# The routed weights' entries made in unit 9, the row DMAs dealt over units 10 to 2, and a shorter choice

**Trace summary.** The page is one execution under the profiler, slowest core; times in us unless marked ns, Lnnn a source line. Parts: engine busy times, 40 slices in busy tenths (PEclk is TensorE's granted clock), DMA queues, the critical chain, the costliest instruction groups (busy, mean ns, idle before and its releaser), DMA issues. The chain is left out here.

```text
span 942.9 us, 22512 instructions
## 1 busy us (share of the span) xinstructions
PE 839.1 (89%) x6292; PEld 560.2 (59%) x6292; DVE 733.6 (78%) x1971; ACT 625.2 (66%) x1274; POOL 597.8 (63%) x599
## 2 busy tenths in 40 slices
PE   4499999999999999999999998530999999899996
PEld 1244455544545444544544534320999999899996
DVE  4878989889889889889888888655667776566674
ACT  4397888788788688788788668200665655456653
POOL 4415457478778778778778668667455554465554
PEclk9699999999999999999999999855999999999998
DMA  9664224234334233334323302614553332333340
GB/s 283 148 150 100 63 71 103 66 83 110 99 86 106 84 96 94 104 90 108 95 71 97 104 24 86 191 51 136 130 137 108 107 106 65 104 106 109 98 115 21
DMA packets 93670, 96.79 MB, mean 103 GB/s; under 512 B 18637, under 2 KB 69077, under 8 KB 93552
## 3 DMA queue, kind: packets, MB, share of 16 engines
q1 hardware_dynamic: 81568, 70.36, 29.8%
q0 software_dynamic: 10112, 22.18, 7.2%
q10 hardware_dynamic: 1872, 2.82, 0.9%
HBM read 40.63 MB, written 25.85 MB: 71 GB/s over the span
## 5 line engine op out<-in xcount | busy, mean ns | idle before, releaser
L681 DVE SCALAR_TENSOR_TENSOR probs<-ps_s,cap 128x1024 f32<-128x1024 f32 x256 | 304.8, 1211 | 28.8 <-PE ps_s L424 26.0
L538 ACT ACTIVATE probs<-probs 128x1024 f32<-128x1024 f32 x256 | 260.9, 1053 | 21.1 <-DVE probs L681 20.6
L1312 ACT ACTIVATE hidT<-ps_h,b_now 128x128 f32<-128x128 f32 x560 | 159.7, 368 | 111.6 <-PE ps_h L1272 80.7
L1038 POOL TENSOR_TENSOR ctx_n<-ctx_n,prod 128x512 f32<-128x512 f32 x112 | 145.1, 1296 | 72.3 <-DVE prod L703 71.5
L424 PE MATMUL ps_s<-q_stack,k_stack 128*128 128x512 f32 x512 | 158.7, 431 | 14.7 <-DMA k_stack<-ctx_n 9.3
L1272 PE MATMUL ps_h<-xT,w_now 128*128 128x128 f32 x1120 | 150.6, 278 | 3.7 <-DVE xT L1330 3.7
L1282 PE MATMUL ps_y<-probs,hidT 128*128 x1120 | 150.1, 277 | 0.1
L1272 PEld LDWEIGHTS ps_h<-xT,w_now 128*128 128x128 f32 x1120 | 138.6, 195 | 4.0 <-DVE xT L1330 3.9
L544 ACT ACTIVATE ctx_sb<-ps_c 128x512 f32<-128x512 f32 x128 | 75.7, 591 | 98.0 <-PE ps_c L434 97.5
L434 PE MATMUL ps_c<-probs,v_sb 128*32 128x512 f32 x1024 | 138.1, 612 | 0.0
L1282 PEld LDWEIGHTS ps_y<-probs,hidT 128*128 128x128 f32 x1120 | 137.3, 193 | 1.2 <-issue 0.8
(11 more groups left out here) (169 smaller groups left out, 1041.8 us busy)
## 6 DMA issues: line engine op xcount, KB each, us to landing
q_stack<-part SPq DMA_DIRECT2D x256, 64.0 KB
k_stack<-part SPq DMA_DIRECT2D x224, 64.0 KB, 2.0
rows<-sorted_scratch SPq DMA_DIRECT2D x70, 129.0 KB, 2.1
rows<-sorted_scratch SPq DMA_DIRECT2D x70, 65.0 KB, 2.4
rows<-mid_scratch SPq DMA_DIRECT2D x70, 64.0 KB, 2.0
x_res<-x_dram SPq DMA_DIRECT2D x8, 512.0 KB
x_in<-x_dram SPq DMA_DIRECT2D x7, 512.0 KB, 4.3
probs<-adjT_dram ACTq DMA_DIRECT2D x4, 512.0 KB, 7.9
```

The costliest lines, as they stand in the source:

```text
L538: act.activation(buf, buf, ACT.Exp).then_inc(probs_ready, 1)
L681: dve.scalar_tensor_tensor(out=probs[:, u % RING, 2 * hp:2 * hp + 2, :], in0=ps_s[hp][:, :, :], scalar=-CLIP, in1=c, op0=ALU.max, op1=ALU. ...
L1038: pool.tensor_tensor(dst, dst, prod[:, u % 2, :, :], ALU.add).then_inc(summed, 1)
L1312: act.activation(hidT[:, n % 2, m, :], ps_h[n % 2][m // 2][:, m % 2 * P:m % 2 * P + P], ACT.Gelu, bias=b1_now[:, n % 4, m:m + 1]).then_inc ...
```

**Timings so far.**

| | before |
|---|---|
| time, median of 3 (lowest to highest) | 943.85 us (942.35 to 943.99) |
| profiled execution: its time / its span | 944.76 us / 942.9 us |
| mean granted TensorE clock | 0.954 |
| busy TensorE / DVE / ScalarE / GpSimd | 839.1 / 733.6 / 625.2 / 597.8 us |

**Reference program.**

```python
x = x + gnn(layernorm(x), adj, ...)           # 4 heads; softmax within each chunk of 128 keys
def ffn(x, Wg, bg, W1, b1, W2, b2):           # on layernorm(x)
    gate_logits = xf @ Wg + bg
    top_w, top_i = jax.lax.top_k(gate_logits, 2)
    top_w = softmax(top_w)
    w_dense = sum(one_hot(top_i, 8) * top_w[..., None], axis=1)
    for e in range(8):
        h = gelu(xf @ W1[e] + b1[e])
        out = out + w_dense[:, e:e + 1] * (h @ W2[e] + b2[e])
x = x + ffn(layernorm(x))
```

**Change tried.**

- `LISTING`: rows 0 and 1 in unit 10, one row each in units 11 to 13, two each in units 14 and 15; `LATE_LISTING`: rows 9 and 10 in unit 0, 11 to 13 in unit 1, 14 and 15 in unit 2. The last batch's `LAST_LISTING` stays.
- `entries` runs in unit 9, in the last batch in unit 6 as it did.
- `choose` compares the experts' indices as they are, without a copy in float first.
- The two weights of a token are made by one operation each step, where there were two.

```diff
--- before.py
+++ after.py
@@ -48,8 +48,8 @@
           7: ("k", 0), 8: ("cT", 1), 9: ("wo", 1), 10: ("v", 0), 11: ("k", 1), 12: ("q", 1), 13: ("v", 1),
           14: ("yT", 0), 15: ("yT", 1)}
 
-LISTING = {7: (0,), 8: (1, 2), 9: (3, 4), 10: (5, 6), 14: (7,), 15: (8, 9)}
-LATE_LISTING = {0: (10, 11), 1: (12, 13), 2: (14, 15)}
+LISTING = {10: (0, 1), 11: (2,), 12: (3,), 13: (4,), 14: (5, 6), 15: (7, 8)}
+LATE_LISTING = {0: (9, 10), 1: (11, 12, 13), 2: (14, 15)}
 LAST_LISTING = {7: (0, 1), 8: (2, 3), 9: (4, 5), 10: (6, 7), 11: (8, 9), 12: (10,), 13: (11,), 14: (12, 13), 15: (14, 15)}
 QK_ORDER = ((0, 0), (1, 0), (1, 1), (0, 1))
 NEXT = ("xT", "q", "k", "v")
@@ -106,9 +106,8 @@
         stats_at = {("g", 0): ("g0", slice(0, 4)), ("g", 1): ("gy", slice(0, 4)), ("y", 0): ("gy", slice(4, 8)),
                     ("y", 1): ("y1", slice(0, 4))}
         logit, top, topi = sb("logit", [P, T, EX]), sb("top", [P, T, 8]), sb("topi", [P, T, 8], U32)
-        topf, expert_f = sb("topf", [P, T, 2]), sb("expert_f", [P, T, 2])
-        low_is = [sb(f"low_is{k}", [P, T]) for k in range(2)]
-        part_w, weight_w = [sb(f"part_w{k}", [P, T]) for k in range(2)], sb("weight_w", [P, T])
+        expert_f, low_is = sb("expert_f", [P, T, 2]), sb("low_is", [P, T, 2])
+        part_w, weight_w = sb("part_w", [P, T, 2]), sb("weight_w", [P, T])
         gap, egap = sb("gap", [P, T]), sb("egap", [P, T])
 
         hot = sb("hot", [P, T + 1, 2 * EX], BF16)
@@ -766,13 +765,12 @@
                     ins = dve.max_index(topi[:, t, :], top[:, t, :], logit[:, t, :])
                 step(ins)
                 dve.tensor_tensor(gap[:, :], top[:, :, 1], top[:, :, 0], ALU.subtract).then_inc(gap_ready, 1)
-                step(dve.tensor_copy(topf[:, :, :], topi[:, :, 0:2]))
                 if b >= 1:
                     dve.wait_ge(slots_ready, b)
                 for k, lower_or_higher in enumerate((ALU.min, ALU.max)):
-                    ins = dve.tensor_tensor(expert_f[:, :, k], topf[:, :, 0], topf[:, :, 1], lower_or_higher)
+                    ins = dve.tensor_tensor(expert_f[:, :, k], topi[:, :, 0], topi[:, :, 1], lower_or_higher)
                 for k, order in enumerate((ALU.is_lt, ALU.is_gt)):
-                    ins = dve.tensor_tensor(low_is[k][:, :], topf[:, :, 0], topf[:, :, 1], order)
+                    ins = dve.tensor_tensor(low_is[:, :, k], topi[:, :, 0], topi[:, :, 1], order)
                 step(ins)
                 for k in range(2):
                     ins = dve.tensor_tensor(hot[:, 0:T, k * EX:(k + 1) * EX],
@@ -782,14 +780,12 @@
 
             def entries(b, par):
 
-                first_w, second_w = xy[par][:, :, D + 1], xy[par][:, :, 2 * D + 2]
+                both_w = xy[par][:, :, D + 1:2 * D + 3:D + 1]
                 dve.wait_ge(egap_ready, b + 1)
-                for k in range(2):
-                    dve.tensor_tensor(part_w[k][:, :], egap[:, :], low_is[k][:, :], ALU.max)
+                dve.tensor_tensor(part_w[:, :, :], egap[:, :].unsqueeze(2).to_broadcast([P, T, 2]), low_is[:, :, :], ALU.max)
                 step(dve.tensor_scalar(weight_w[:, :], egap[:, :], 1.0, None, ALU.add))
                 step(dve.reciprocal(weight_w[:, :], weight_w[:, :]))
-                dve.tensor_tensor(first_w, part_w[0][:, :], weight_w[:, :], ALU.mult)
-                dve.tensor_tensor(second_w, part_w[1][:, :], weight_w[:, :], ALU.mult)
+                dve.tensor_tensor(both_w, part_w[:, :, :], weight_w[:, :].unsqueeze(2).to_broadcast([P, T, 2]), ALU.mult)
                 dve.tensor_copy(xy[par][:, :, 2 * D + 3].bitcast(I32), token_no[:, bass.ds(b * T, T)])\
                     .then_inc(listing_ready, 1)
 
@@ -841,7 +837,7 @@
                             choose(b - 2)
                         if s == 5:
                             slots(b - 2, par)
-                        if s == 6:
+                        if s == (6 if b == B - 1 else 9):
                             entries(b - 2, par)
 
             def find_edges(j):
```

**Effect.** Slower: a run takes 2.0% more time than it did.

| | before | changed |
|---|---|---|
| time, median of 4 (lowest to highest) | 943.92 us (942.35 to 949.47) | 963.32 us (961.18 to 964.59) |
| ratio, 95% interval | | 1.0205 (1.0180 to 1.0231) |
| span of the profiled execution | 942.9 us | 960.5 us |
| DVE's waits for the row DMAs, batches 3 to 7 | 1.20, 2.11, 0.70, 0.63, 0 us | 5.53, 5.52, 5.50, 5.49, 0.96 us |
| from the first to the second output sum of a batch (units 3 to 10), batches 3 to 6 | 29.38, 29.37, 29.38, 29.37 us | 29.66, 29.43, 30.84, 29.78 us |

The kernel became 2.05% slower. The page of the changed kernel first: its span, the busy time of DVE and GpSimd, and the granted TensorE clock in 40 slices.

What follows compares the result with a forecast made beforehand. The prediction took DVE, nearly full during attention, and its wait for GpSimd's row DMAs to bound the kernel. 943.85 + 21 (later rows) - 4.5 (saved operations) - 3 (made up later) = 957.5 us, range 944 to 968 us.

Steps and rivals of the forecast that it cites:

- The chain to the wait: Unit 12 to unit 3: GpSimd's last row goes out 4.6 us later, DVE's wait grows to some 5 us; +21 us.
- What was to be won: Six batches: one multiplication less, perhaps the surplus of the first one, some 0.75 us each; together -4.5 us.
- The step behind the wait: After DVE's wait in unit 3: a seventh of the stall is made up in DVE's later waits for TensorE, -3 us.
- The way to the other side: GpSimd and DVE reach unit 12 early, additional rows fit, wait unchanged, saved operations remain: 940 us; faster 0.15.

**Why the prediction was right in direction and short in size.**

**The main cause.** The change makes the kernel slower because it packs all 16 row DMAs of a batch into units 10 to 2, where GpSimd has no time left; the last rows go out about 4.5 us later, and DVE, which must not overwrite their buffer, waits for them at the first output sum of a batch, in unit 3. The waits grew from 4.64 to 23.00 us in all. With the new deal alone, everything else as before, the kernel took 968.68 us against 943.35 us; with the fewer operations alone, 942.56 us; and with 1.9 us of other work taken from GpSimd in the changed kernel (most of the output bias left out) the waits fell from 5.5 to 3.6 to 3.9 us and the time from 963.32 to 955.11 us.

**The chain to the wait held.** The forecast was a last row that goes out 4.6 us later and a wait of some 5 us. The trace shows 4.54 us in batches 5 and 6, counted from the gate sum of unit 1, and waits of 5.5 us in batches 3 to 6; they are a little longer because DVE, with the shorter choice, reaches the sum some 0.3 us earlier. That the wait lies on the path held as well: from the gate sum to the output sum these two batches took 14.7 us, where they took 10.2 us. In total the forecast was 21 us, and the waits grew by 18.4 us. Batches 3 and 4 had already waited 1.20 and 2.11 us before, where 0.65 was assumed for all. Batch 7 was taken at 3 us, and its wait is only 0.96 us, but it paid 2.5 us up to the sum (11.80 against 9.34 us): an operation of its choice, which took 0.17 us before, took 1.77 us beside a late sum of GpSimd.

**The step that failed was the one behind the wait.** The prediction said that a seventh of the stall is made up later, in DVE's waits for TensorE: 3 us back. Instead more was lost there. TensorE stands still for 5.2 us in the wait and then runs at a granted clock of 0.50 (1.2 GHz; 0.50 to 0.66 on average over the 5 us from the output sum on): in batch 5 four score matmuls took 2.06 us instead of 1.17 us. With TensorE given matmuls to do in the wait, nothing else changed, the clock stayed at 1.00 in two batches, and from their first output sum (unit 3) to their second (unit 10) they took 28.3 us, where the changed kernel took 29.66, 29.43, 30.84 and 29.78 us. Against 28.3 us that is 1.4 + 1.1 + 2.5 + 1.5 = 6.5 us lost to the clock. Where the clock stays up, little is made up either: batch 2 of the changed kernel, which has no wait, took 28.61 us, only 0.3 us more. The Trainium skill, "TensorE: Matmul & The Clock Gate", section "What's actually happening", has it that throttled is the default state and that activity releases it. By that rule the trace agrees: 1.00 before the pause, 0.50 behind it.

**What was to be won was sized about rightly, and only partly by the operations.** The forecast was 4.5 us, 0.75 us in each of six batches. From the first to the second output sum a batch that has its clock takes 28.3 us where it took 29.37: 1.06 us less, in five batches 5.3 us. Little of it is that operations are missing: with the operations changed and the entries left in unit 6 this stretch took 29.28 to 29.30 us, and the merged multiplication 834 ns. In unit 9, where GpSimd is idle at that time, it takes 189 ns. The new deal alone did not shorten the stretch either (29.69 us in batch 2 with it and without it; 28.61 us in the changed kernel). So by elimination the move of the entries, which was not run by itself, brings nearly all of the 1.06 us.

**The balance** of the two traced executions. Up to the first output sum batches 2 to 7 took 18.5 us more: 18.4 us of waits and 1.6 us in batch 7's choice, less some 1.5 us that DVE saves ahead of the sums. Behind it batches 3 to 6 lost 6.5 us to the clock, and batches 2 to 6 won 5.3 us. Batch 7 took 2.0 us less there (28.36 against 30.38 us), which is no gain of the change: in the kernel before the clock fell to 0.50 at 552 us, behind a pause of TensorE of 1.46 us, and six of the seven other traces, where it did not fall, have 28.4 to 28.8 us (30.0 us in the seventh, where it fell). With the -0.2 us of the other stretches of attention that makes 17.5 us, of 17.6 us of span. Two more differences cancel: the trace of the kernel before is 1.6 us late at the gate sum of batch 2, where the change does nothing yet (170.55 us; 167.8 to 169.3 us in all other traces), and the changed kernel's expert phase, which the change leaves as it was, took 1.8 us longer (326.7 to 330.0 us in the eight traces).

**Where luck came in.** The forecast of 957.5 us (its terms as written add up to 957.35) is 5.8 us short of the measured 963.32 us. The step behind the wait was off by 9.5 us, +6.5 instead of -3; waits that came 2.6 us below the forecast and batch 7's 2.0 us of clock lost in the kernel before hid part of it.

**The way to the other side** was that GpSimd, free in units 7 to 9, would take up the additional rows. It took up what fitted: its pause before unit 12's sum shrank from 1.56 to 0.31 us. It can't do more, as the rows of a batch can only be sent once their entries are made, now in unit 9.

**What to carry to other kernels.**

When work moves along an engine that runs its program in order, add up that engine's time and its pauses in the stretch that the work is packed into, up to the point where another engine waits for the last piece; the average load (63% of the span here before, 62% after) says nothing of it. A wait that stops the matrix engine can cost more than its own length when the clock falls in it, so look at the granted clock right behind the wait before counting on a catching up. The length of the pause is no measure of that loss: behind pauses of 3.3 to 3.6 us the clock was 0.50 in four batches of four, and behind one of 2.7 to 2.8 us it fell in two of four. And a small operation that costs five times its twin is a hint to look at what the neighbouring engine does at that time.

**What the runs showed that was not expected.**

In these traces small operations of DVE with both inputs in SBUF that met a sum of GpSimd ended only with it. In the kernel before, the multiplication of the entries, 750 ns long (its twin: 161 ns), ends 0.02 to 0.04 us after GpSimd's sum that it overlaps. Timeline of DVE in the kernel before:

```profile
338.01 0.74 DVE L791 TENSOR_TENSOR xy<-part_w,weight_w 128x8 f32<-128x8 f32 x1
338.68 0.16 DVE L792 TENSOR_TENSOR xy<-part_w,weight_w 128x8 f32<-128x8 f32 x1
```

Timeline of GpSimd in the kernel before:

```profile
337.64 1.09 POOL L1055 TENSOR_TENSOR xy<-xy,x_res 128x512 f32<-128x512 f32 x1
```

337.64 + 1.09 is 338.73 us, and the multiplication ends at 338.75 us. In all six batches with this work the overlapped multiplication behaved so, and in the changed kernel, in a unit where GpSimd was idle, the same product took 189 ns. With two additional rows behind unit 12 instead of four, GpSimd's delayed sum met the choice in unit 2, and there two operations of 8 columns took 2.06 us instead of 0.28. The Trainium skill, "SBUF — State Buffer", section "Who interferes with whom", says that a DVE instruction with two SBUF inputs contends with a GpSimd instruction that reads SBUF. By that rule the trace agrees: the multiplication has two such inputs and ends with GpSimd's sum, while the reciprocal just ahead of it, with one input, took 0.20 us within the same sum.

The changed kernel pays for this in batch 7, where the difference of the two highest logits meets a late sum of GpSimd. Timelines of DVE and of GpSimd in the changed kernel:

```profile
548.59 1.77 DVE L767 TENSOR_TENSOR gap<-top 128x8 f32<-128x8 f32 x1
```

```profile
549.02 1.30 POOL L1034 TENSOR_TENSOR ctx_n<-ctx_n,prod 128x512 f32<-128x512 f32 x1
```

It ends 0.04 us after the sum, but it started 0.43 us before it, beside the last 0.4 us of a row DMA; the pair in the choice of unit 2 started 0.66 us before its sum, in the same way. Why they were held already there stays open, as beside a row DMA alone such a pair took 0.28 us.

The wait in the kernel before varied (0.63 to 2.11 us) because the rows' landing did: 2.42 us from the start of the last row to DVE's sum in batches 5 and 6, 2.92 us in batch 3, 3.82 us in batch 4. In the changed kernel it was 2.40 to 2.47 us in all five, but with two additional rows instead of four it was up to 3.44 us. Why it varies stays open.
